# A convolution-attention hybrid on eight cores: row maxima, FFN signs and probability rings rearranged

### What does this kernel compute?

```python
xn = group_norm(x) * gn1_scale + gn1_offset
q, k, v = split(w_qkv @ xn + b_qkv)
att = softmax((q * d**-0.25) @ (k * d**-0.25).T)      # 8 heads, 1024 x 1024 each
x = xn + group_norm(w_out @ (att @ v) + b_out) * gn2_scale + gn2_offset
h = rmsnorm(layer_norm(x)) * g                        # layer 1: attention with phi() in place of softmax
Q, K = phi(wq h), phi(wk h);  KV = sum_s(K * v);  Z = Q . sum_s(K)
t = x + wo @ (Q * KV / (Z + 1e-6))
wb = sign(weight - mean(weight)) * mean(abs(weight))  # the FFN: binary weights
y = layer_norm(t) @ wb + bias
t = t + round(clip(y, -1, 1) * 7) / 7
```

### What was edited?

In the V phase the eleven row-maximum steps stand at channel groups 2, 5, 8, ... 31, where they stood at every second group from 10 on; the first transpose comes after group 25. The FFN means are made inside the V phase (after group 18, in bank 1), and the signs are one ScalarE activation of the function Sign with the negated mean as its bias, in step 5; the casts of the other weights are placed in other steps. The sign of the factor of 7 is turned with that of the signs. In the loop `P32` has three slots and `Ph` and `Pl` four each; the added ones lie in `xl`, which the loop does not read. `AV` follows three units behind the scores, both of its halves after `MX`, and `Y` one unit later. The transposed maxima go to bank 5 (bank 0 for the first head), with the waits that this needs.

```diff
--- before.py
+++ after.py
@@ -44,9 +44,9 @@
 ROUND = 12582912.0
 UNITS = H * HF * 4
 MX_AHEAD = 11
-MX_FROM = CT * TT - 2 * MX_AHEAD
-MX_TR0 = MX_FROM + 16
-MX_AT = {MX_FROM + 2 * x + (x >= TT): x for x in range(MX_AHEAD)}
+MX_AT = {n: x for x, n in enumerate((2, 5, 8, 11, 14, 17, 20, 22, 26, 28, 31))}
+MX_TR0 = 25
+FMEAN_AT = 18
 F_SHARED = 6
 ZB = TH // 4
@@ -170,9 +170,9 @@
         Kf = R3[:, T:3 * T].rearrange("p (s t) -> p s t", t=T)
         fo = R3[:, T:5 * T].rearrange("p (s c) -> p s c", c=C)
-        P32 = RP[:, 0:2 * T].rearrange("p (s t) -> p s t", t=T)
-        Ph = f16v(RP, 2 * T, 3 * T).rearrange("p (s t) -> p s t", t=T)
-        Pl = f16v(RP, 2 * T + 3 * T // 2, 3 * T).rearrange("p (s t) -> p s t", t=T)
+        P32 = [RP[:, 0:T], RP[:, T:2 * T], xl[:, 0:2, :].rearrange("p c t -> p (c t)").bitcast(F32)]
+        Ph = [f16v(RP, 2 * T + s * T // 2, T) for s in range(3)] + [xl[:, 2, :]]
+        Pl = [f16v(RP, 2 * T + (3 + s) * T // 2, T) for s in range(3)] + [xl[:, 3, :]]
         hb = RP[:, 0:TT * C].rearrange("p (t c) -> p t c", c=C)
         Yf = RP[:, 0:CT * T].rearrange("p (f c t) -> p f c t", f=HF, c=CT)
         kvp = RP[:, CT * T:CT * T + TH]
@@ -190,6 +190,10 @@
             return PS[:, 4 + k % 2, 0:4 * YW].rearrange("p (t e) -> p t e", e=YW)
+        def tr_bank(h):
+
+            return 0 if h == 0 else 5
+
         def half(hf):
             return slice(hf * TH, (hf + 1) * TH)
@@ -197,7 +201,7 @@
...
         wv_in, ffn_in, wout_in, wo_in, w1_in = sem("wv_in"), sem("ffn_in"), sem("wout_in"), sem("wo_in"), sem("w1_in")
         memsets, k2_ms, cols_ok = sem("memsets"), sem("k2_ms"), sem("cols_ok")
-        f_sum, f_mean, sign_ok = sem("f_sum"), sem("f_mean"), sem("sign_ok")
+        f_sum, f_mean, f7_in, sign_ok = sem("f_sum"), sem("f_mean"), sem("f7_in"), sem("sign_ok")
         wp_hi, wp0_lo, wpr_sc, wpr_lo = sem("wp_hi"), sem("wp0_lo"), sem("wpr_sc"), sem("wpr_lo")
         wv_hi, wv_lo, wr_hi, w1_hi, w1_lo = sem("wv_hi"), sem("wv_lo"), sem("wr_hi"), sem("w1_hi"), sem("w1_lo")
         g1_mean_in, g1_mean, g1_var_in, g1_var = sem("g1_mean_in"), sem("g1_mean"), sem("g1_var_in"), sem("g1_var")
@@ -386,8 +390,6 @@
                 h, tt = x // 8, x % 8
                 if tt == 0:
                     pe.wait_ge(k1q1[h % 3], 64 * (h // 3 + 1))
-                    if h > 0:
-                        pe.wait_ge(m_row, h)
                 if x == 0:
                     pe.wait_ge(qk_lo, 8)
                 else:
@@ -401,7 +403,9 @@
                 pe.wait_ge(mx_red, 8 * h + 8)
                 if h == 0:
                     pe.wait_ge(c_in, 16 * 4)
-                pe.transpose(PS[0:TT, 6, 0:P], mx[:, h % 2, :], ident[:]).then_inc(mt_ps, 1)
+                elif h > 1:
+                    pe.wait_ge(y_ok, 2 * h - 2)
+                pe.transpose(PS[0:TT, tr_bank(h), 0:P], mx[:, h % 2, :], ident[:]).then_inc(mt_ps, 1)
             for st in range(TT):
@@ -421,11 +425,13 @@
                         MX(MX_AT[CT * st + c])
                     if CT * st + c == MX_TR0:
                         TR(0)
-
-            pe.wait_ge(memsets, 3)
-            pe.wait_ge(f_sum, 2)
-            pe.wait_ge(v_lo, TT - 1)
-            pe.matmul(PS[:, 4, 0:2], ones_mean[:], fstat[:, 0:2], start=True, stop=True).then_inc(f_mean, 1)
+                    if CT * st + c == FMEAN_AT:
+                        pe.wait_ge(memsets, 3)
+                        pe.wait_ge(f_sum, 2)
+                        pe.matmul(PS[:, 1, 0:2], ones_mean[:], fstat[:, 0:2], start=True, stop=True).then_inc(f_mean, 1)
+
+            pe.wait_ge(f7_in, 2)
+            pe.wait_ge(m_row, 1)
             for p in range(8, 4 * PAIRS):
                 QK(p)
@@ -459,15 +465,17 @@
                         pe.wait_ge(sign_ok, 1)
                     if kp == 0 and g >= 8:
                         pe.wait_ge(y_ok, g // 4 - 1)
+                    if g % 8 == 4 and g // 8 < H - 1:
+                        pe.wait_ge(m_row, g // 8 + 2)
                 kt = 2 * kp + c
                 for q in range(4):
                     dst = acc(g // 4)[:, q, :]
                     a = slice(c * TH + q * P, c * TH + (q + 1) * P)
-                    pe.matmul(dst, Ph[:, g % 3, a], V[:, kt, h * VW:h * VW + YW],
+                    pe.matmul(dst, Ph[g % 4][:, a], V[:, kt, h * VW:h * VW + YW],
                               start=(kt == 0 and q == 0), stop=False, skip_group_check=True)
-                    pe.matmul(dst[:, 0:D], Ph[:, g % 3, a], V[:, kt, h * VW + YW:(h + 1) * VW],
+                    pe.matmul(dst[:, 0:D], Ph[g % 4][:, a], V[:, kt, h * VW + YW:(h + 1) * VW],
                               start=False, stop=False, skip_group_check=True)
-                    ins = pe.matmul(dst, Pl[:, g % 3, a], V[:, kt, h * VW:h * VW + YW],
+                    ins = pe.matmul(dst, Pl[g % 4][:, a], V[:, kt, h * VW:h * VW + YW],
                                     start=False, stop=(kt == TT - 1), skip_group_check=True)
                 if c == 1:
                     ins.then_inc(av_mm, 1)
@@ -492,13 +500,15 @@
                 if x % 8 == 0 and x // 8 <= H:
                     TR(x // 8 - 1)
-                for what in (("a0", "m", "a1") if x % 8 == 0 else ("m", "a0", "a1")):
-                    if what == "m" and x < UNITS:
-                        MX(x)
-                    if what[0] == "a" and g >= 2:
-                        AV(g - 2, int(what[1]))
+                if x < UNITS:
+                    MX(x)
+                if g >= 3:
+                    AV(g - 3, 0)
+                    AV(g - 3, 1)
                 if g in YT_AT:
                     YT(YT_AT[g])
+            AV(UNITS - 2, 0)
+            AV(UNITS - 2, 1)
             def OP(o, hf, cs):
@@ -739,12 +749,6 @@
                     act.wait_ge(memsets, 3)
                 affine(V[:, st, :].rearrange("p (h e) -> p h e", e=VW)[:, :, 0:D],
                        PS[:, 4 + st % 2, :].rearrange("p (h d) -> p h d", d=D)).then_inc(v_hi, 1)
-                if st == 0:
-                    act.wait_ge(xl_p, 2)
-                    act.wait_ge(xl_d, 2)
-                    x_off(0)
-                if st == 3:
-                    x_off(1)
                 if st in (1, 2):
                     act.wait_ge(ffn_in, 16)
@@ -752,10 +756,20 @@
                         act.wait_ge(f_sum, 1)
                     nc.scalar.activation(wsg[:].rearrange("p c o -> p (c o)"), w_ffnin, ACT.Copy if st == 1 else ACT.Abs,
                                          accum_out=fstat[:, st - 1:st]).then_inc(f_sum, 1)
-                if st in (4, 5):
-                    rest_hi(wuh, w_outin, wout_in, st - 4)
-                if st in (6, 7):
-                    rest_hi(woh, w_oin, wo_in, st - 6)
+                elif st in (0, 3):
+                    rest_hi(wuh, w_outin, wout_in, st // 3)
+                elif st in (4, 6):
+                    rest_hi(woh, w_oin, wo_in, st // 2 - 2)
+                elif st == 5:
+
+                    act.wait_ge(f7_in, 1)
+                    act.wait_ge(f_sum, 2)
+                    nc.scalar.activation(wsg[:].rearrange("p c o -> p (c o)"), w_ffnin, ACT.Sign,
+                                         bias=fstat[:, 2:3]).then_inc(sign_ok, 1)
+                else:
+                    act.wait_ge(xl_p, 2)
+                    act.wait_ge(xl_d, 2)
+                    x_off(0)
             for p in range(8, 4 * PAIRS):
                 qk_evac(p)
@@ -764,21 +778,21 @@
                     act.wait_ge(w1_in, 16)
                     affine(w1h[:, c, 0:m], w_1in[:, c, 0:m], gsc[:, 0, c:c + 1]).then_inc(w1_hi, 1)
                     affine(w1h[:, c, m:], w_1in[:, c, m:], gsc[:, 1, c:c + 1]).then_inc(w1_hi, 1)
-                elif p < 14:
-                    x_off(p - 10)
+                elif p < 15:
+                    x_off(p - 11)
             for g in range(UNITS):
                 act.wait_ge(s_mm, g + 1)
                 if g == 0:
                     act.wait_ge(wpr_lo, PAIRS + 3)
                     act.wait_ge(wv_lo, 2)
-                if g >= 2:
-                    act.wait_ge(plo, g - 1)
-                nc.scalar.activation(P32[:, g % 2, :], pair_bank(g % 2), ACT.Exp, bias=LNPS,
+                if g >= 3:
+                    act.wait_ge(plo, g - 2)
+                nc.scalar.activation(P32[g % 3], pair_bank(g % 2), ACT.Exp, bias=LNPS,
                                      scale=0.125 / (WS * WS)).then_inc(p32, 1)
-                if g >= 3:
-                    act.wait_ge(av_mm, g - 2)
-                nc.scalar.activation(Ph[:, g % 3, :], pair_bank(g % 2), ACT.Exp, bias=LNPS,
+                if g >= 4:
+                    act.wait_ge(av_mm, g - 3)
+                nc.scalar.activation(Ph[g % 4], pair_bank(g % 2), ACT.Exp, bias=LNPS,
                                      scale=0.125 / (WS * WS)).then_inc(phi, 1)
             act.wait_ge(yt_mm, 8)
             affine(yTh[:, CT - 1, half(1)], PS[:, 6, :], bias=cols16[:, 8 + CT - 1:8 + CT]).then_inc(yt_hi, 1)
```

(25 more changed lines are left out.)

### What did one profiled run look like?

One profiled execution on the slowest core, in us unless ns is written; L12 is line 12 of the kernel. 1 busy time (PEld: TensorE's weight loads), 2 busy tenths in 40 slices (PEclk: granted clock), 3 DMA queues, 4 the chain that ended last, 5 costly groups with the idle time before them and its releaser, 6 DMA issues.

```text
span 366.7 us, 6972 instructions; the slowest of 8 cores (364.4 to 366.7 us)
## 1 busy us (share of the span) xinstructions
PE 327.2 (89%) x2941; PEld 177.1 (48%) x2941; DVE 245.7 (67%) x378; ACT 218.2 (59%) x271; POOL 209.1 (57%) x110
## 2 busy tenths in 40 slices
PE   0199999998999999999999999996889999999990
PEld 0134433443456556565656565543645445455540
DVE  2698558789666666676666464236877456899887
ACT  1272464357989898988899899044666222422562
POOL 2179704990699999999999999302610000212153
PEclk9999999999999999999999999999699999999997
DMA  7991592200012212130301100000000000000014
GB/s 181 309 338 56 138 311 67 59 1 0 2 29 60 55 36 61 28 84 6 89 2 31 31 2 2 2 0 0 2 0 2 1 1 2 0 2 0 2 63 166
DMA packets 8303, 20.34 MB, mean 55 GB/s; under 512 B 1616, under 2 KB 2000, under 8 KB 7632
## 3 DMA queue, kind: packets, MB, share of 16 engines
q1 hardware_dynamic: 8272, 19.90, 19.1%
HBM read 11.49 MB, written 2.10 MB: 37 GB/s over the span
## 4 chain that ended last, share of the span: by engine, by line
PE 43%; POOL 37%; DVE 12%; DMA 3%; ACT 3%; issue 2%; SPq 0%; POOLq 0%; DVEq 0%; ACTq 0%
POOL RP L912 36%; PE PS L299 9%; PE PS L300 9%; PE PS L301 9%; DMA xn<-in_xT 3%; PE PS L346 3%; PE PS L357 2%; PE PS L396 2%; PE PS L574 2%; DVE R L1159 1%; DVE ffn_sign L1054 1%; DVE R L1259 1%; PE PS L365 1%; PE PS L374 1%; DVE R L1262 1%
## 5 line engine op out<-in xcount | busy, mean ns | idle before, releaser
L912 POOL TENSOR_TENSOR RP<-RP 128x1024 f16<-128x1024 f32 x64 | 135.4, 2130 | 13.9 <-ACT RP L781 12.9
L1031 DVE TENSOR_REDUCE mx<-PS 128x1 f32<-128x1024 f32 x64 | 78.4, 1225 | 40.8 <-PE PS L396 40.3
L777 ACT ACTIVATE RP<-PS 128x1024 f32<-128x1024 f32 x64 | 65.5, 1024 | 13.5 <-POOL RP L912 6.3
L781 ACT ACTIVATE RP<-PS 128x1024 f16<-128x1024 f32 x64 | 65.2, 1019 | 0.0
L466 PEld LDWEIGHTS PS<-V,RP 128*128 128x128 f16 x512 | 47.1, 96 | 22.6 <-POOL RP L912 19.6
L466 PE MATMUL PS<-V,RP 128*128 128x65 f16 x512 | 54.5, 194 | 3.8 <-POOL RP L912 3.8
L468 PE MATMUL PS<-V,RP 128*128 128x64 f16 x512 | 54.4, 195 | 0.0
L470 PE MATMUL PS<-V,RP 128*128 128x65 f16 x512 | 54.1, 193 | 0.0
L468 PEld LDWEIGHTS PS<-V,RP 128*128 128x128 f16 x512 | 47.5, 97 | 3.1
L448 PE MATMUL PS<-R 128*128 128x512 f16 x128 | 48.5, 379 | 0.3 <-DVE R L1017 0.3
L449 PE MATMUL PS<-R 65*128 65x512 f16 x128 | 48.7, 380 | 0.0
(11 more groups left out here) (190 smaller groups left out, 653.4 us busy)
## 6 DMA issues: line engine op xcount, KB each, us to landing
R<-R SPq DMA_DIRECT2D x48, 128.0 KB, 2.4
R<-in_w SPq DMA_DIRECT2D x1, 2048.0 KB, 13.7
out<-R SPq DMA_DIRECT2D x8, 256.0 KB, 2.0
xn<-in_xT SPq DMA_DIRECT2D x3, 512.0 KB, 7.3
RP<-in_w_pairs SPq DMA_DIRECT2D x3, 512.0 KB, 12.1
RP<-in_w_v SPq DMA_DIRECT2D x1, 1024.0 KB, 11.6
R<-in_w_ffn SPq DMA_DIRECT2D x1, 1024.0 KB, 16.8
R<-in_w_out SPq DMA_DIRECT2D x1, 1024.0 KB, 17.9
```

The lines of the kernel that those rows point to most:

```text
L777: nc.scalar.activation(P32[:, g % 2, :], pair_bank(g % 2), ACT.Exp, bias=LNPS, scale=0.125 / (WS * WS)).then_inc(p32, 1)
L781: nc.scalar.activation(Ph[:, g % 3, :], pair_bank(g % 2), ACT.Exp, bias=LNPS, scale=0.125 / (WS * WS)).then_inc(phi, 1)
L912: nc.gpsimd.tensor_tensor(Pl[:, g % 3, :], P32[:, g % 2, :], Ph[:, g % 3, :], ALU.subtract).then_inc(plo, 1)
L1031: vec.tensor_reduce(mx[:, h % 2, tt:tt + 1], PS[:, 6:8, :], AX.XY, ALU.max).then_inc(mx_red, 1)
```

### How fast was the old version?

| | before |
|---|---|
| time, median of 3 | 369.44 us (369.27 to 369.55) |
| the profiled execution | 368.87 us |
| its span, slowest core | 366.7 us (cores 364.4 to 366.7) |
| TensorE busy | 327.2 us, 89% |
| VectorE busy | 245.7 us, 67% |
| ScalarE busy | 218.2 us, 59% |
| GpSimd busy | 209.1 us, 57% |
| mean granted TensorE clock, slowest core | 0.984 |

### What was expected?

The prediction took TensorE as the bound before the attention loop and GpSimd in it; 1.5 + 1.1 - 0.2 + 0.8 = 3.2 us, from 369.44 to 366.2 us, range 365.3 to 368.6.

### What happened to the run time?

The kernel now needs 1.6% less time.

The kernel after takes 363.41 us (median of 4 runs, 363.05 to 363.51) against 369.36 us (369.23 to 369.55) for the kernel before on the same chip. The ratio is 0.9837, 95% interval 0.9820 to 0.9854. That is 5.95 us less, where 3.2 us were forecast; the time lies under the stated range.

The account below looks back on a forecast made before the run.

Parts of the forecast that it names:

- Ahead of the loop: V phase and projections: spread row-maximum pairs save 1.5 us, signs moved to ScalarE 1.1, less 0.2 for the first maximum.
- an early first maximum: V phase: the first maximum, at about 44.0 us, needs evictions ending at about the same time; 0.2 us taken off.
- In the loop: Attention loop: GpSimd's 64 subtractions bound it, 135.37 us busy in 137.60; deeper rings remove at most idle time, 0.8 us.
- That the saved time reaches the end: Behind the loop: nothing changes there, so the loop's earlier end is carried to the end of the kernel.
- The strongest counter-case: Loop: new ScalarE and VectorE collisions lengthen each of 64 subtractions by 0.07 us, costing 4.5 us; end about 370.7 us.

### Why was the prediction too small?

The direction was right and the size was not: 3.2 us forecast, 5.95 us measured. The forecast was a sum of a part ahead of the attention loop, 2.4 us, and a part in it, 0.8 us.

**Ahead of the loop** it held. It said that most row-maximum pairs of the V phase cost 0.17 us of waiting, 1.5 us in all, and that VectorE's making of the FFN signs stops TensorE for another 1.1 us; 0.2 us were taken off for an early first maximum. On the slowest core the V phase became 1.4 us shorter and the projections behind it 1.2. With this half of the change alone the cores took 2.6 us less (363.76 against 366.36), and the first GpSimd subtraction of the loop came 2.4 us earlier (2.0 with the whole change), both as means over the cores. TensorE's nine waits for the reduction of a row maximum became two, and the stop before the projections of the last head pairs is gone.

**In the loop** the step that failed is this one: deeper rings "can remove at most its idle time, of which I count 0.8 us". GpSimd was rightly named as the bound, but the term was too small in two ways. From the first to the last subtraction GpSimd was idle for 2.08 us (busy 133.25 of 135.33), of which the prediction counted 0.8 without saying why; all of it went. And the engine's own work was taken to be what the profile calls busy. The records of its subtractions are about 0.04 us longer than the engine is taken: they are 2.13 us long and start 2.09 us apart when nothing holds them. So another 1.66 us of waits (133.25 us busy before, 131.59 after, for the same 64 subtractions) lay inside time that looked busy. Across the 63 distances between their starts the mean was 2.148 us and is 2.089: 63 x 0.059 = 3.7 us, and the loop fell from 135.3 to 131.6 us. The term of 0.8 us is really 3.7 us, and that is nearly the whole error.

**The main cause of the larger gain** is that two waits were removed together, each of which hides the other:

- A handshake. With two slots for the fp32 exponentials, ScalarE can't begin unit g before GpSimd has ended the subtraction of unit g-2, and GpSimd can't begin g before ScalarE has made both exponentials of g. Subtraction, 1.02 and about 0.9 us of exponentials and the releases are 4.24 us for two units, 2.12 each, where GpSimd needs 2.09 and ScalarE, given a third slot, starts a unit every 2.04. With two slots ScalarE can't get ahead, and so nothing makes up for a late unit.
- Late scores at each head change. The next head's maxima overwrite the bank in which the transposed maxima stand, so they stand behind VectorE's copy (0.28 us) and between the two halves of AV. At a head change TensorE therefore stands idle for 0.26 us, waiting for a subtraction, where it would otherwise make those maxima, and the next scores start 2.58 us after the last ones; those that follow come after another 2.29 us, as the next pair of maxima waits for the late reduction of this one. ScalarE idles 0.27 and 0.35 us before two units of each head; with the third slot added it is 0.58 and 0.35 us. The change gives the transposed maxima another bank and puts the next maxima ahead of AV. These two belong together, and what each is worth alone was not measured.

The third slot alone took the loop to 134.4 us, the other bank (with that order) alone to 133.8 us, both together to 132.1 us: 0.9 and 1.5 us alone, 3.2 together. With a ring of three but late scores, each head change takes back the 0.05 us a unit by which ScalarE gets ahead; with punctual scores but a ring of two, it may not get ahead at all. The whole change with the ring of the fp32 exponentials put back to two slots has a loop of 133.8 us, 2.2 longer than with three. The rest of the change is worth the last 0.5 us, most of it in two late units near the end of the loop. They are late with the V-phase half alone and on time in the whole change even with two slots for the fp32 exponentials, so it is the fourth slots of the fp16 parts, AV's third unit of distance or both that end them. With the transposed maxima in their old bank these two are worth more (132.5 us where the third slot alone has 134.4).

**That the saved time reaches the end** held on the slowest core: from the last subtraction to the end it has 136.9 us where it had 136.8. It missed on two of the eight cores, which have 138.5 us there, for a reason told in the last section; they had been early enough to end at 360.8 and 360.9 us, under the slowest core's 361.1.

**The strongest counter-case**, that the subtractions become longer by new collisions, did not come about: their records are 2.14 us instead of 2.13 on average, and their pitch fell. TensorE, busy for 130.62 of 135.33 us in the loop before, was no bound by its amount of work either: it is busy for 127.58 of 131.59 us and keeps up with the faster pitch.

### What carries over to other kernels?

- How much an engine can gain in a loop is read from the distance of its starts, at the fastest stretch of the loop, and not from its busy share. A pattern of unequal pitches (2.09, 2.15, 2.09, 2.15, 2.21, 2.29) is a wait, even where no idle time is shown.
- Where two engines hand a ring of two slots to each other, add up the round trip over two units. If it is longer than two units of the slower engine (here 4.24 against 4.18 us), every unit waits. A third slot ends that and lets the faster engine get ahead, but it pays in full only once no other lateness takes the lead away: here 0.9 us of loop by itself, and 1.7 us (133.8 to 132.1) once the scores came in time.
- Two such waits can hide each other. Trying one part at a time would have shown 0.85 and 1.25 us for what is 3.1 us together, by the mean spans of the cores.

### What was not expected of the hardware?

In the kernel after, cores 0 and 4 of the profiled execution need 138.5 us from the last subtraction to the end, the others 136.6 to 136.9. Their granted TensorE clock fell at the end of the loop. Timeline of core 0 of the kernel after (TensorE, start, us):

```profile
220.38 0.20 PE L474 MATMUL PS<-V,RP 128*128 128x65 f16 x1 [0.71 <-POOL RP L926]
...
222.47 0.20 PE L474 MATMUL PS<-V,RP 128*128 128x65 f16 x1 [1.18 <-POOL RP L926]
...
225.01 0.63 PE L304 MATMUL PS<-R,wout_hi 128*128 128x512 f16 x1
225.44 0.63 PE L305 MATMUL PS<-R,wout_lo 128*128 128x512 f16 x1
```

Before that, TensorE waits for the last two subtractions, 0.71 and 1.18 us; then the matmuls of the output projection start 0.43 us apart where 0.22 is usual, for some 3.3 us. The granted clock of core 0 in that stretch (TensorE's busy time comes first, the clock is the third number from the end):

```profile
223.20:226.40 3.20, 3.20 (x14) 1.24 (x12) 0.00 (x0) 0.00 (x0) 1.30 (x1) 0.50 0.02 5
```

0.50 is the lower of the clock's two levels, 1.2 GHz. With the transposed maxima put back in bank 6 the same shows on six of eight cores, which have the long tail of 138.4 to 138.5 us (core 0 has a granted clock of 0.50 from 226 to 228 us), so that kernel loses part of its gain again: its loop is only 0.8 to 0.9 us longer than that of the kernel after, its gain 1.3 us smaller (365.05 us against 369.73, where the kernel after has 363.41 against 369.36). In the kernel before no core shows it at the end of the loop, where its two last waits are 0.36 and 0.72 us. The Trainium skill, TensorE: Matmul & The Clock Gate, section "What's actually happening", says that recent activity of TensorE sets its clock, at one of two levels; the trace agrees as far as this goes: 0.50 and 1.00 are the levels seen, and the fall comes right behind two waits that are longer than those of the kernel before. That it is these waits that do it is not shown, as the other six cores have them too and keep the clock.
